# Weight conversions in slices of 128 rows by 2816 numbers, and another number of them in each stage

### Which function is being tuned?

```python
# x: (8, 2048, 1024) float32; one transformer layer
x = x + attn(layernorm(x))     # 16 heads, softmax inside 8 chunks of 256 tokens
x = x + ffn(layernorm(x))
...
# ffn: 8 experts, 2 per token, intermediate 1408; and a shared expert, intermediate 2816
scores = jax.nn.softmax(x_flat @ gate_w.T, axis=-1)
_, topk_ids = jax.lax.top_k(scores, 2)
gu = jnp.einsum('nh,eih->nei', x_flat, experts_gate_up)
h = jax.nn.silu(gu[..., :1408]) * gu[..., 1408:]
expert_out = jnp.einsum('nei,ehi->neh', h, experts_down)
out = jnp.einsum('neh,ne->nh', expert_out, w)      # w: scores of the two chosen, 0 elsewhere
shared = jax.nn.silu(x_flat @ shared_gate_w.T) * (x_flat @ shared_up_w.T) @ shared_down_w.T
out = out + jax.nn.sigmoid(x_flat @ shared_expert_gate_w.T) * shared
```

### Which lines change?

A conversion of a gate and up part takes 128 rows by 2816 numbers (an eighth of the columns of one expert) in place of 16 rows by 22528; one of a down part takes 128 rows by 2816 in place of 64 rows by 5632. Each still writes 704 KB. Of the 70, 26 are issued in the attention in place of 14, 28 in the first shared half in place of 36, and 16 in the second in place of 20, these behind its groups 1 and 2 in place of 1 to 3. The attention's are issued in rounds 0 to 5 after the first two squares of each of the two kinds, in round 6 after the first.

```diff
@@ to_bf16
-                    r = (e + 1) * 128 + (16 * q if q < 8 else 64 * (q - 8))
+                    r = (e + 1) * 128
                     if q < 8:
-                        pool.dma_start(d_gub[r - 128:r - 112, :], d_egu[r:r + 16, :]).then_inc(
-                            cv[e + 1], 16)
+                        c = 2816 * q
+                        pool.dma_start(d_gub[r - 128:r, c:c + 2816],
+                                       d_egu[r:r + 128, c:c + 2816]).then_inc(cv[e + 1], 16)
                     else:
-                        pool.dma_start(d_dnb[r - 128:r - 64, :], d_edn[r:r + 64, 0:5632]).then_inc(
-                            cv[e + 1], 16)
+                        c = 2816 * (q - 8)
+                        pool.dma_start(d_dnb[r - 128:r, c:c + 2816],
+                                       d_edn[r:r + 128, c:c + 2816]).then_inc(cv[e + 1], 16)
@@ attention
-                            if n >= 0 and i < 1:
+                            if 0 <= n and i < (2 if n < 6 else 1):
                                 to_bf16(1)
@@ first shared half
-                for c in range(2, 11):
+                for c in range(1, 8):
                     filled(pool, "gu", 0, g, c, 1)
                     to_bf16(1)
@@ second shared half
-                if g > 0:
-                    for c in range(1, 10):
+                if g in (1, 2):
+                    for c in range(1, 9):
                         filled(pool, "gu", 1, g, c, 1)
                         to_bf16(1)
```

### What does the profiler show before the change?

How to read it: one execution, slowest core, us unless ns; L and a number is a source line. 1 busy time by engine, 2 the same in 40 slices (tenths; PEclk the granted TensorE clock), 3 DMA queues, 4 the chain that set the end, 5 groups by cost and what they waited for, 6 DMA issues and landing times.

```text
span 1734.6 us, 28793 instructions; the slowest of 8 cores (1680.1 to 1734.6 us)
## 1 busy us (share of the span) xinstructions
PE 1426.9 (82%) x8310; PEld 741.0 (43%) x8457; DVE 607.9 (35%) x1324; ACT 479.8 (28%) x924; POOL 613.6 (35%) x572
## 2 busy tenths in 40 slices
PE   6899999863779595919999748898998988999995
PEld 4566566521234242404454314444444444444442
DVE  3355555341869484711342201121211121112111
ACT  2355555640112120202112012222222222222221
POOL 4465555310011010100111023555555554555552
PEclk9999999976899897959999968999999999999998
DMA  9754543699899999999999974857566665754222
GB/s 190 147 78 106 119 85 71 118 188 223 126 150 124 147 122 144 106 163 165 152 107 126 117 117 159 229 110 187 108 179 115 177 151 142 172 135 97 27 37 37
DMA packets 67980, 227.82 MB, mean 131 GB/s; under 512 B 36734, under 2 KB 36990, under 8 KB 59264
## 3 DMA queue, kind: packets, MB, share of 16 engines
q0 software_dynamic: 58048, 191.25, 65.8%
q1 hardware_dynamic: 9792, 34.72, 6.6%
HBM read 585.74 MB, written 100.27 MB: 395 GB/s over the span
## 4 chain that ended last, share of the span: by engine, by line
PE 49%; DMA 21%; DVE 11%; another core or an unknown queue 7%; issue 5%; DVEq 4%; ACT 2%; POOL 1%; ACTq 0%; SPq 0%; POOLq 0%
PE pb L251 47%; DVE arena L1243 7%; DMA arena<-out 5%; DMA arena<-gub,arena 5%; DMA xn2d<-arena 3%; DMA arena<-sgu 3%; DMA arena<-wk 2%; DVEq L1242 2%; DMA arena<-edn,arena 1%; DVE arena L1469 1%; DVEq L1081 1%; ACT arena L1009 1%; PE pb L562 1%; PE pb L332 1%
## 5 line engine op out<-in xcount | busy, mean ns | idle before, releaser
L251 PE MATMUL pb<-arena 128*128 (+7 forms) x7185 | 1371.8, 348 | 222.7 <-DVE arena L1469 110.7
L251 PEld LDWEIGHTS pb<-arena 128*128 128x128 bf16 (+3 forms) x7332 | 669.3, 101 | 865.6 <-issue 314.7
L1486 DVE TENSOR_TENSOR arena<-pb,arena 128x256 bf16<-128x256 f32 x234 | 91.2, 401 | 593.8 <-ACT arena L1009 573.6
L1243 DVE SCALAR_TENSOR_TENSOR arena<-arena 128x1024 bf16<-128x1024 f32 x144 | 176.5, 1225 | 107.2 <-DMA arena<-out 95.8
L1009 ACT ACTIVATE arena<-pb 128x256 bf16<-128x256 f32 x234 | 82.0, 365 | 342.8 <-PE pb L251 184.9
L784 POOL DMA_INDIRECT arena<-gub,arena x114 | 114.6, 1005 | 148.6 <-PE pb L251 115.9
L982 ACT ACTIVATE arena<-pb 128x512 bf16<-128x512 f32 x88 | 52.6, 597 | 382.8 <-PE pb L251 246.4
L793 POOL DMA_INDIRECT arena<-edn,arena x114 | 113.1, 992 | 91.4 <-PE pb L251 68.3
L878 ACT ACTIVATE arena<-pb,arena 128x256 bf16<-128x256 f32 x256 | 123.8, 567 | 60.3 <-PE pb L251 53.3
L691 POOL DMA_DIRECT2D gub<-egu x56 | 29.8, 532 | 254.6 <-PE pb L251 228.4
L1469 DVE TENSOR_TENSOR arena<-pb,arena 128x512 bf16<-128x512 f32 x88 | 60.5, 689 | 164.9 <-PE pb L251 164.6
(11 more groups left out here) (146 smaller groups left out, 588.2 us busy)
## 6 DMA issues: line engine op xcount, KB each, us to landing
gub<-egu POOLq DMA_DIRECT2D x56, 704.0 KB, 29.8
out<-arena POOLq DMA_DIRECT2D x32, 512.0 KB, 41.5
dnb<-edn POOLq DMA_DIRECT2D x14, 704.0 KB, 38.7
arena<-x SPq DMA_DIRECT2D x16, 512.0 KB, 10.9
out<-arena SPq DMA_DIRECT2D x16, 512.0 KB, 10.8
arena<-out SPq DMA_DIRECT2D x16, 512.0 KB, 27.0
xn2d<-arena SPq DMA_DIRECT2D x16, 256.0 KB, 12.0
arena<-sgu POOLq DMA_DIRECT2D x2, 2048.0 KB, 21.1
```

The lines of the kernel that those rows point to most:

```text
L251: return pe.matmul(o, a, b, start=first, stop=last, skip_group_check=True)
L1243: i = dve.scalar_tensor_tensor(bf(JUNK, C), f32(TP[t % 4], C), 1.0, f32(GWB + 4096 * ((e + 1) % 9), C), ALU.mult, ALU.mult, accum_out=lg[: ...
L1486: dve.tensor_tensor(bf(HR[t % 2] + 512 * g, n), PB[bank][:, n:2 * n], bf(SGR[q % 2], n), ALU.mult).then_inc(sig, 1)
```

### What were the times without the change?

| | |
|---|---|
| time, median of 3 runs | 1745.91 us (1727.6 to 1812.32) |
| profiled execution, its own time | 1736.15 us |
| its span, slowest core | 1734.6 us (cores 1680.1 to 1734.6) |
| PE busy | 1426.9 us, 82% |
| DVE, ACT, POOL busy | 35%, 28%, 35% |
| software DMA queue (POOL's) | 191.25 MB, 65.8% of 16 engines' span |
| hardware DMA queue (SyncE's) | 34.72 MB, 6.6% |
| `gub<-egu` conversions | 56, 704.0 KB each, 29.8 us to landing |
| `dnb<-edn` conversions | 14, 704.0 KB each, 38.7 us to landing |

### What was predicted before the run?

The prediction took the transfer engines to bound the shared halves (PE full at 860 to 940 us) but be half idle in the attention; 46 + 15 - 8 = 53 us gained gave 1692 us, range 1655 to 1745.

### Faster or slower?

The kernel now needs 3.9% less time.

| | before | after |
|---|---|---|
| median | 1736.76 us (1720.33 to 1812.32, 4 runs) | 1656.13 us (1655.61 to 1657.66, 4 runs) |
| ratio of the times, by the runs of 1720.33 and 1727.6 us for before | | 0.9608, 95% interval 0.9572 to 0.9644 |
| span of the profiled execution, slowest core | 1734.6 us | 1654.6 us |
| PE busy | 1426.9 us, 82% | 1441.0 us, 87% |
| software queue | 191.25 MB | 191.25 MB |

The kernel became 3.9% faster (3.6 to 4.3%). The queues moved the same bytes in both. In some executions, of any of these kernels, a part of the cores takes some per cent longer; ratios here leave such runs out (for before those of 1745.91 and 1812.32 us), medians and ranges do not. The trace of before lacks 147 of its 8457 matmuls, under 2%, so its busy time of PE reads a little low.

What follows compares the result with a forecast made beforehand.

Steps and rivals of the forecast that it cites:

- A conversion: Attention, 150 to 300 us: 8 conversions alone in the software queue cost 5.8 us of all sixteen engines each.
- The first half: First shared half, paced by the queue: 8 conversions leave, 46 us of transfer time, nearly all expected back.
- The second half: Second shared half: 4 conversions leave, 23 us; PE full at 860 to 940 us, so 15 counted.
- The attention: Attention: two more conversions in each of six rounds of 40.5 us; 8 us of loss allowed.
- transfer share: Attention: the added conversions raise the transfer engines' share from 0.47 to about 0.75.
- each issue: Attention: POOL pays half a microsecond or more for issuing each added conversion.
- Dearer strided packets: Rival, all conversions: 8 us each, shared halves about 20 us longer, attention 10, some 1775 us; chance of slower 0.11.
- The smaller packets: New slices: smaller packets should let loads of out through sooner, but these still wait on the same bytes.
- The routed part: Last stage, after the shared halves: stays as it was, no gain or loss counted.
- The sum of the forecast: Whole kernel: 46 + 15 - 8 = 53 us gained.

### Why was the prediction right, and where two of its terms missed?

The main cause is shown. The transfer engines of a core were full through both halves of the shared expert, PE waited behind them, and a conversion holds all sixteen for 5.6 to 5.8 us in either form. The change takes twelve of them out of that time and issues them in the attention, where these engines were half idle. Twelve times 5.8 us is 70 us; the first routed request, the start of the last stage, came 75.5 us earlier (median of the cores), and 4.5 of those were gained in the attention. With the new numbers by stage and the old slices the kernel took 0.9589 of the time before; with the new slices and the old numbers 1.0022; with the change itself 0.9608. Where in the two halves the remaining conversions are issued made a difference of 3 us at most: with those of the first half behind later column blocks the first routed request came at 959.1 us, with those of the second spread over three groups at 962.3, in the kernel after at 962.2.

Point by point:

- A conversion forecast at 5.8 us, from a stretch in which nothing else was in the queue: right, and the step that carried the forecast. In the same stretch of the kernel after it took 5.6 us, and the twelve that were moved brought 71 us, 5.9 each, outside the attention.
- The first half, eight conversions or 46 us forecast: right in size. The kernel with eight moved out of the first half and none out of the second started the routed part at 984.9 us in place of 1037.7; less the 2.7 us that its attention gained, that is 50 us. How the gain shows there could mislead: at the router's end 42 us had been gained, but with the new slices alone 30 us were gained at that same point and none at the end of the stage.
- The second half, 15 of 23 us forecast: too little. The prediction discounted it because PE was busy without a gap at 860 to 940 us. But the queue was full then too, and what it had not done was waited for afterwards: in the additions to `out` (ACT waited 32.8 us for them before on the slowest core and not at all after) and in the gather of the first routed tokens, which PE awaited 19.1 us before and 11.4 after. With four conversions put back into this half it took 19.8 us longer, so 20 of the 23 us came back.
- The attention, 8 us of loss forecast: wrong in sign. Its transfer share rose to 0.77, as expected (0.75), and PE waited for no transfer between 150 and 300 us. POOL paid about 0.55 us for each issue, as forecast, but nothing waited for it. The attention ended 4.5 us earlier. In five of its eight rounds one DVE normalisation, which reads and writes SBUF, had stretched to 3.9 us beside four POOL squares, and now takes 1.5; PE's waits for the DVE instruction behind it fell from 7.0 to 2.8 us. With four of the added conversions taken out of the attention again, the rounds with one conversion of each kind had 3.9 us and those with two 1.5, in the same execution. Two issued together, and so four squares in a row again, still gave at most 1.48 us, so a break in the row is not needed for it. What remains is the moment at which DVE arrives, 0.15 us into the four squares or 0.70; that it is this which decides is inferred and was not tried by itself.
- Dearer strided packets, the strongest way to the other side, at 8 us a conversion: they were not dearer, 5.6 us against 5.8. The forecast of that case was also too low for the price it named: the 44 conversions left in the two halves at 8 us are 352 us, against 325 for 56 at 5.8, so 27 us longer and not 20.
- The smaller packets, said to let the loads of `out` through sooner without paying: right on both. The loads landed in 15.4 us in place of 28.0 with the slices alone, and the time did not move.
- The routed part, said to stay: by the median core it took 684 us in place of 674. Over the profiled executions of all kernels whose routed part is the same it lay between about 668 and 685, with no order by what was changed, so this is not put down to the change.

The sum of the forecast was 53 us; as measured its terms are 50 and 20 us for the two halves and 4.5 gained where 8 were to be lost, 74.5 together, beside 75.5 at the start of the routed part. In the time of the whole kernel 68 us of that arrived. The predicted time, 1692 us, was the 53 us taken from a median of 1745.91 us that was itself one of the longer executions; the runs of before that count in the ratio have a mean of 1724 us. So of the 36 us between 1692 and 1656 about 22 lie in the starting value and 14 in the sum, both the same way, and the measured time is only 1 us inside the forecast range of 1655 to 1745.

By the Trainium skill, "SBUF — State Buffer", "Who interferes with whom", DVE and GpSimd share a pair of ports under an exclusive lock. The trace agrees that one holds up the other: the normalisation took 3.89 us while four squares ran at their full pace of about 1.0 us each, and 0.81 us where POOL was idle. The page's "SBUF: two separate sides" has the lock held for one whole instruction; here the DVE instruction, begun during the first of the four squares, ended 0.56 us after the last, and the measurement decides. Whether it stood still through all four is not shown.

### What carries over to other kernels?

Where the transfer engines are full for a whole stage, as in the two shared halves here, count each transfer moved out of it at its full transfer time (70 us for twelve by this count, 71 measured), also in the parts of the stage in which the matmuls run without a gap, because the queue is waited for later. Move such work to where the share of these engines is low, and take its price from a stretch in which nothing else is in that queue. A transfer that lands sooner is no gain while the same queue has as much left to do: with the new slices alone the loads landed 13 us sooner and the kernel took the same time. Judge a stage by the point at which the next one starts, not by a mark within it. And check the starting value of a forecast too: here it was off by 22 us, and the sum by 14.

### What did the runs show of the hardware that was not expected?

A float32 to bf16 conversion from memory to memory cost nearly the same in 16 rows of 90 KB and in 128 rows of 11 KB, counted on the float32 side: 5.8 and 5.6 us of all sixteen engines for 704 KB written. But the form changed what others got: with the old numbers by stage, loads of 512 KB on the hardware queue landed in 28.0 us beside the first form and 15.4 us beside the second, while the additions in the software queue went from 38.9 to 51.2 us. And an instruction of DVE that met a block of four POOL instructions took 3.9 us where it came 0.70 us into the block, and 1.5 us where it came 0.15 us into it.
